# One fused Perceiver layer stack: first loads split, side work of the context branches moved, masked attention and convolution rewritten, filler matmuls added

**Profiler page.** The page is one execution under the profiler, slowest core; times in us unless marked ns, Lnnn a source line. Parts: engine busy times, 40 slices in busy tenths (PEclk is TensorE's granted clock), DMA queues, the critical chain, the costliest instruction groups (busy, mean ns, idle before and its releaser), DMA issues.

```text
span 336.1 us, 5302 instructions
## 1 busy us (share of the span) xinstructions
PE 264.8 (79%) x1982; PEld 198.5 (59%) x1982; DVE 197.8 (59%) x564; ACT 114.3 (34%) x284; POOL 42.1 (13%) x36
## 2 busy tenths in 40 slices
PE   0599996558959998379799999986898166765997
PEld 0247554457735556258786777875797025554996
DVE  1258886564767786743826775422376653843585
ACT  1069894003405434213144454413221011610221
POOL 3010000000029000000040006430000500001000
PEclk9999999759999999659999999998799769975999
DMA  7999970000000000000081000045002000000000
GB/s 210 395 420 398 347 316 2 2 0 2 1 0 0 2 3 0 3 0 0 2 309 65 2 3 0 3 141 233 2 0 81 31 0 2 0 0 0 2 1 10
DMA packets 3609, 25.11 MB, mean 75 GB/s; under 512 B 448, under 2 KB 832, under 8 KB 1824
## 3 DMA queue, kind: packets, MB, share of 16 engines
q1 hardware_dynamic: 3584, 24.77, 19.6%
HBM read 24.70 MB, written 0.07 MB: 74 GB/s over the span
## 4 chain that ended last, share of the span: by engine, by line
PE 67%; DVE 19%; ACT 6%; issue 3%; DMA 3%; POOL 1%; SPq 0%; DVEq 0%; ACTq 0%; POOLq 0%
PE bank L725 13%; PE bank L914 8%; PE bank L925 5%; PE bank L741 5%; PE bank L791 4%; PE bank L658 4%; PE bank L667 3%; PE bank L1042 3%; DMA ctxT<-in_ctxT 3%; PE bank L673 3%; PE bank L753 2%; PE bank L1019 1%; DVE xn L1610 1%; PE bank L684 1%; PE bank L1125 1%
## 5 line engine op out<-in xcount | busy, mean ns | idle before, releaser
L725 PE MATMUL bank<-big_b,big_a 128*128 128x512 f32 x64 | 36.3, 653 | 3.9 <-DVE big_a L1207 2.3
L741 PEld LDWEIGHTS bank<-early,probs 128*128 128x128 f32 x192 | 23.7, 141 | 24.1 <-issue 19.8
L500 ACT ACTIVATE probs<-bank,negmax 128x512 f32<-128x512 f32 x32 | 22.0, 687 | 36.0 <-DVE negmax L1253 36.0
L385 POOL TENSOR_TENSOR nw<-nw,minus_half 128x1 f32<-128x1 f32 x13 | 7.2, 551 | 192.6 <-DVE nw L1180 153.2
L741 PE MATMUL bank<-early,probs 128*128 128x128 f32 x192 | 28.9, 273 | 1.4 <-ACT kv L509 1.1
L1253 DVE TENSOR_REDUCE negmax<-bank 128x1 f32<-128x512 f32 x32 | 22.1, 691 | 11.2 <-PE bank L725 10.5
L1436 DVE SCALAR_TENSOR_TENSOR act_a<-probsT,bank 128x256 f32<-128x256 f32 (+2 forms) x24 | 13.3, 552 | 22.0 <-ACT probsT L544 21.9
L658 PE MATMUL bank<-early 128*128 128x128 f32 x132 | 20.6, 317 | 2.4 <-DVE x L1453 0.4
L544 ACT ACTIVATE probsT<-bank 128x256 f32<-128x256 f32 (+2 forms) x24 | 11.6, 489 | 31.5 <-PE bank L914 31.5
L914 PE MATMUL bank<-xnT,f_w 128*128 128x128 f32 x160 | 20.5, 278 | 0.8 <-DVE big_a L1445 0.8
L658 PEld LDWEIGHTS bank<-early 128*128 128x128 f32 x132 | 18.2, 165 | 4.0 <-DVE x L1720 0.7
(11 more groups left out here) (357 smaller groups left out, 530.4 us busy)
## 6 DMA issues: line engine op xcount, KB each, us to landing
f_w<-in_f_w SPq DMA_DIRECT2D x3, 1024.0 KB, 19.7
late<-in_late SPq DMA_DIRECT2D x1, 2970.5 KB, 17.5
f_w<-in_f_w SPq DMA_DIRECT2D x1, 2048.0 KB, 24.1
f_w<-in_f_wg SPq DMA_DIRECT2D x1, 2048.0 KB, 8.1
f_w<-in_f_wd SPq DMA_DIRECT2D x2, 1024.0 KB, 8.1
f_wg<-in_f_wg SPq DMA_DIRECT2D x1, 1536.0 KB, 29.3
f_wu<-in_f_wu SPq DMA_DIRECT2D x1, 1536.0 KB, 28.6
f_wd<-in_f_wd SPq DMA_DIRECT2D x1, 1536.0 KB, 30.9
```

The lines of the kernel that those rows point to most:

```text
L500: act.activation(probs[:, i % 2, :], src, ACT.Exp, bias=negmax[:, i:i + 1], accum_out=den[:, i:i + 1]).then_inc(probs_ready, 1)
L725: pe.matmul(banks[i % 2][:, :], q, keys, start=True, stop=True).then_inc(scores_in_psum, 1)
L741: ins = pe.transpose(banks[2 + i % 2][:, c * 128:(c + 1) * 128], probs[:, i % 2, c * 128:(c + 1) * 128], ident)
```

**Timings so far.**

| what | value |
|---|---|
| time, median of 3 runs | 340.29 us (339.97 to 342.56) |
| the profiled execution: its own time, span | 338.01 us, 336.1 us |
| busy PE, PE weight loads, DVE, ACT, POOL | 79%, 59%, 59%, 34%, 13% |
| chain that ended last, share by engine | PE 67%, DVE 19%, ACT 6%, issue 3%, DMA 3%, POOL 1% |
| mean granted TensorE clock | 0.914 of full speed |
| linear attention, 59 to 76 us: PE busy, granted clock | 9.96 of 17.00 us, 0.61 |
| causal attention, 134 to 152 us | 10.35 of 18.00 us, 0.62 |
| LSTM, 222 to 237.5 us | 11.21 of 15.50 us, 0.86 |
| masked attention, 258 to 284 us | 12.75 of 26.00 us, 0.80 |
| state space, 284 to 308 us | 14.96 of 24.00 us, 0.79 |

**Reference program.**

```python
x = x + L0_xattn(layernorm(x), ctx)     # 16 heads, clip, softmax over 512 keys
x = x + L0_attn(layernorm(x))           # causal linear attention, relu features
x = x + L0_ffn(layernorm(x))            # 8 experts, top 2, relu
x = x + L1_xattn(layernorm(x), ctx)
x = x + L1_attn(layernorm(x))           # causal softmax attention, RoPE
x = x + L1_ffn(layernorm(x))
x = x + L2_xattn(layernorm(x), ctx)     # 16 heads of 64
x = x + L2_attn(layernorm(x))           # LSTM over the 4 batch entries
x = x + L2_ffn(layernorm(x))
x = x + L3_xattn(ctx, layernorm(x), mask)   # 2 heads, keys = 512 context rows + 32 latents
x = x + L3_attn(layernorm(x))           # state-space block
x = x + L3_ffn(layernorm(x))
# L3_xattn, its core
xn, ln = layernorm(ctx, g, b), layernorm(latents, g, b)
kv = concat([xn @ Wkv.T, ln @ Wlkv.T], axis=1)
attn = einsum(rmsnorm(q) * SCALE, rmsnorm(k))
attn = softmax(where(full_mask, attn, -max))
# L3_attn, its core
xBC = silu(depthwise_conv(xBC, conv_w, 7 taps) + conv_b)
y = scan(state * exp(A dt) + x B, C)
```

**Modification.** The first loads are cut so that x, the first 401 columns of the small weights and the context of the first batch entry come first, the rest behind them, and later loads wait for these. PE runs twelve matmuls on a zeroed tile before any data is there. Values and keys of layer 1 move from the first feed-forward into the linear attention, the layer-3 keys and values into the causal attention, as side work between the steps of the attention; sums of squares of the context move from DVE to ScalarE activations. In the masked attention the mask is added by matmuls with the identity into PSUM, the scores no longer wait for the normalisation of q, and the division comes after the product with the values. All four groups of channels are convolved on PE; the tap products double on POOL and are cut into pieces, and they start later. The two decay matrices go through one exponential. `fill` puts identity transposes into the LSTM, the masked attention and the state-space block; `keep_warm` has nine instead of twelve, three more behind the transpose.

```diff
-            sp.dma_start(early[:, :], dram["early"]).then_inc(load["early"], 16)
             sp.dma_start(x[:, :], dram["x"]).then_inc(load["x"], 16)
-            sp.dma_start(ctxT[0:DC, :], dram["ctxT"]).then_inc(load["ctxT"], 16)
+            sp.dma_start(early[:, 0:n_first], dram["early"][:, 0:n_first]).then_inc(load["early_first"], 16)
+            sp.dma_start(ctxT[0:DC, 0:SK], dram["ctxT"][:, 0:SK]).then_inc(load["ctxT_first"], 16)
+            sp.dma_start(early[:, n_first:n_early], dram["early"][:, n_first:n_early]).then_inc(load["early_rest"], 16)
+            sp.dma_start(ctxT[0:DC, SK:B * SK], dram["ctxT"][:, SK:B * SK]).then_inc(load["ctxT_rest"], 16)
+            sp.wait_ge(load["early_rest"], 16)
+            sp.wait_ge(load["ctxT_rest"], 16)
+            sp.dma_start(rows[:, :], dram["rows"].partition_broadcast(128)).then_inc(load["rows"], 16)
...
-            sp.dma_start(rows[:, :], dram["rows"].partition_broadcast(128)).then_inc(load["rows"], 16)
...
-            sp.dma_start(taps, dram["taps"].partition_broadcast(128)).then_inc(load["taps"], 16)
+            sp.dma_start(taps_bc, dram["taps"].partition_broadcast(128)).then_inc(load["taps"], 16)
+            sp.dma_start(taps_x, dram["taps_x"].partition_broadcast(128)).then_inc(load["taps_x"], 16)
...
+            def multiply_taps(tapped, a, first, last):
+                for k in range(first, last):
+                    ins = pool.tensor_tensor(tapped[:, k, :], tapped[:, k, :], w("m_in", 128, a, a + 256), ALU.mult)
+                return ins
+
+            pool.wait_ge(c3_dve, 9)
             pool.wait_ge(load["taps"], 16)
-            pool.tensor_tensor(tapped, taps, w("m_in", 128, 512, 768).unsqueeze(1).to_broadcast([128, TAPS, 256]),
-                               ALU.mult).then_inc(tapped_ready, 1)
+            multiply_taps(tapped_bc, 512, 0, TAPS).then_inc(tapped_ready, 1)
+            pool.wait_ge(load["taps_x"], 16)
+            multiply_taps(tapped_x, 256, 0, 2)
             rstd(12)
+            pool.wait_ge(xn_ready, 10)
...
-                        if e in (2, 3):
-                            context_values(e, 7)
-                        elif e >= 4:
-                            context_keys(1, e - 4, 7)
+                        context3_squares(e, e + 1)
...
+                for b in range(B):
+                    context_values(b, SIDE_BANK[b])
+                for b in range(B):
+                    context_keys(1, b, SIDE_BANK[B + b])
...
+            def context3_squares(first, last):
+                for k in range(first, last):
+                    if k == 0:
+                        act.wait_ge(mean3_ready, 1)
+                    else:
+                        act.wait_ge(var3_ready, k)
+                    act.activation(squares3, ctxk[:, k, :], ACT.Square, bias=mean3[:, k:k + 1],
+                                   accum_out=var3[:, k:k + 1]).then_inc(var3_ready, 1)
...
+            def fill(n, bank=7):
+
+                for _ in range(n):
+                    pe.transpose(banks[bank][:, 0:T], ident, ident)
...
+                for _ in range(KEEP_WARM_LATE):
+                    pe.transpose(banks[2][:, 0:T], ident, ident)
...
+                    if layer == 0 and e == 4:
+                        pe.wait_ge(cw_ready, 1)
+                        pe.transpose(banks[7][0:8, 0:T], cw[:, :], ident).then_inc(cwT_in_psum, 1)
+                    if layer == 0 and e == 5:
+                        pe.wait_ge(cwT_ready, 1)
+                        pe.matmul(banks[7][:, 256:256 + D], cwT[:, :], w("f0_b2", 8), start=True, stop=True).then_inc(cwT_in_psum, 1)
...
-                    if layer == 0 and 2 <= e < E:
-
...
-                if layer == 0:
-                    pe.wait_ge(cw_ready, 1)
...
                     ins.then_inc(mix_pe, 1)
+                pe.wait_ge(mix_act, act0)
+                side(1)
+                side(2)
                 pe.wait_ge(mix_dve, dve0 + shifted + 2)
-                pe.wait_ge(mix_act, act0)
+                pe.wait_ge(mix_act, act0 + shifted)
...
+                side(3)
+                side(4)
                 pe.wait_ge(mix_dve, dve0 + shifted + 3)
                 pe.transpose(banks[7][:, 0:T], inverse[:, :, :].rearrange("p g n -> p (g n)"), ident).then_inc(mix_pe, 1)
+                side(5)
...
+                def side(i):
+
+                    if 2 <= i < B + 2:
+                        pe.wait_ge(v_ready, B + i - 1)
+                    elif i >= B + 2:
+                        pe.wait_ge(keys_ready, i - 1)
+                    if i < B:
+                        context_values(1, i, SIDE_BANK[i])
+                    else:
+                        context_keys(1, i - B, SIDE_BANK[i])
+
+                token_attention(0, 1, 0, side)
+                pe.wait_ge(keys_ready, 6)
                 pe.matmul(banks[2][:, 0:D], oT[:, :], w("a_wo"), start=True, stop=True).then_inc(mix_pe, 1)
+                side(6)
+                side(7)
 
...
-                token_attention(LIN_DVE, 2, HG)
+                token_attention(LIN_DVE, 2, HG, context3_kv)
+                pe.wait_ge(c3_act, 4 + 6)
                 pe.matmul(banks[2][:, 0:D], oT[:, :], w("r_wo"), start=True, stop=True).then_inc(mix_pe, 1)
+                context3_kv(6)
+                context3_kv(7)
...
+                fill(7)
...
+                def masked(h):
+
+                    pe.matmul(banks[3 + 2 * h][:, :], ident, mask_add, start=True, stop=False, skip_group_check=True)
+                    pe.matmul(banks[4 + 2 * h][:, 0:T], ident, w("batch_add"), start=True, stop=False, skip_group_check=True)
+
+                pe.wait_ge(x_ready, 9)
+                pe.wait_ge(pool_set, SET_L3)
+                masked(0)
                 pe.wait_ge(c3_dve, 3)
                 pe.transpose(banks[7][:, 0:T], z2[:, :], ident).then_inc(q_in_psum, 1)
+                masked(1)
...
-                        pe.matmul(banks[3 + h][b * S:(b + 1) * S, :], q3bd[:, h, b * S:(b + 1) * S],
-                                  k3T[:, b * SK:(b + 1) * SK], start=True, stop=True)
-                    pe.matmul(banks[5 + h][:, 0:T], q3bd[:, h, :], kl3T, start=True, stop=True).then_inc(c3_pe, 1)
+                        pe.matmul(banks[3 + 2 * h][b * S:(b + 1) * S, :], q3bd[:, h, b * S:(b + 1) * S],
+                                  k3T[:, b * SK:(b + 1) * SK], start=False, stop=True, skip_group_check=True)
+                fill(7)
+                pe.wait_ge(c3_dve, 6)
+                pe.transpose(banks[2][:, 0:T], z2[:, :], ident).then_inc(c3_pe, 1)
+                pe.wait_ge(c3_dve, 7)
                 for h in range(H3):
...
-                pe.wait_ge(c3_dve, 9)
-                pe.transpose(banks[5][:, 0:T], inverse[:, :, :].rearrange("p g n -> p (g n)"), ident).then_inc(c3_pe, 1)
-                pe.wait_ge(c3_act, 20)
-                pe.wait_ge(c3_dve, 10)
-
...
+                    pe.matmul(banks[4 + 2 * h][:, 0:T], q3bd[:, h, :], kl3T, start=False, stop=True,
+                              skip_group_check=True).then_inc(c3_pe, 1)
+                fill(14)
...
-                pe.wait_ge(c3_dve, 11)
+                fill(3, 1)
+                pe.wait_ge(c3_dve, 12)
+                pe.transpose(banks[4][:, 0:T], xn[:, :], ident).then_inc(c3_pe, 1)
+                pe.wait_ge(c3_act, 23)
                 pe.matmul(banks[0][:, 0:D], oT[:, :], w("x3_wo"), start=True, stop=True).then_inc(y_full, 1)
...
+                def convolve(bank, j, tapped):
+                    for k in range(TAPS):
+                        ins = pe.matmul(bank[:, j * T:(j + 1) * T], tapped[:, k, j * 128:(j + 1) * 128], xpad[:, :, k:k + S],
+                                        start=False, stop=k == TAPS - 1, skip_group_check=True)
+                    return ins
...
+                pe.matmul(banks[6][:, 256:264], xnT[:, :], w("m_in", 128, 768, 776), start=True, stop=True).then_inc(mix_pe, 1)
+                pe.wait_ge(mix_act, a + 1)
                 pe.wait_ge(tapped_ready, 1)
-                pe.wait_ge(mix_act, CAU_ACT + 2 * B + 1)
-                for j in range(2):
-                    for k in range(TAPS):
-                        ins = pe.matmul(banks[4][:, j * T:(j + 1) * T], tapped[:, k, j * 128:(j + 1) * 128], xpad[:, :, k:k + S],
-                                        start=k == 0, stop=k == TAPS - 1)
-                ins.then_inc(mix_pe, 1)
+                convolve(banks[4], 0, tapped_bc)
+                convolve(banks[4], 1, tapped_bc).then_inc(mix_pe, 1)
                 pe.matmul(banks[1][:, 0:256], xnT[:, :], w("m_in", 128, 0, 256), start=True, stop=True).then_inc(mix_pe, 1)
+                pe.wait_ge(tapped_ready, 2)
+                convolve(banks[0], 0, tapped_x)
...
-                    pe.matmul(banks[2 + i][:, :], w(name), big_a[:, i * 512:i * 512 + 512], start=True, stop=True).then_inc(mix_pe, 1)
-                pe.wait_ge(mix_dve, d + 5)
```

(122 more changed lines are left out.)

342 lines of the change are left out of this document (160 added, 182 removed).

**After the run.** Faster: a run takes 11.1% less time than it did.

The changed kernel takes 302.11 us (median, 301.93 to 304.85) against 340.13 us of the kernel before beside it: ratio 0.889, interval 0.883 to 0.895, 38 us less. The profiled execution is the slowest of its runs, 304.85 us; its span is 302.6 us at a mean granted clock of 0.961 (before 0.914).

A forecast was written before the change was run, and what follows sets the result against it. The prediction took the kernel as one serial chain of sublayers, bounded by what stands on it. Its terms summed to 34 us, less 3 us taken back: 340.3 - 31 = 309 us, 300 to 320 in 8 of 10 cases.

The forecast's parts named there:

- terms for work: Savings forecast along the serial chain: start 8 us, side work 13, masked attention 8, state space 3.
- terms for the clock: Better clock in thin stages and shorter warm-up, 2 us; warm passes at the start were counted in its 8 us.
- Start: Kernel start: data at about 6 us instead of 10.59, plus warm passes; 8 us saved.
- About as much again: Kernel start: warm passes save about as much as the earlier data; 8 us for both.
- Side work: Linear attention, first feed-forward, layer-3 keys and values: 18.4 us leave the chain, 13 us counted because some delays the attentions.
- Masked attention: Later tap products remove DVE's 4.04 us stall; mask additions, q normalisation and turned inverse leave the chain: 8 us together.
- State space: State-space block: DVE taps leave the chain, PE gets twice the convolution, the 3.67 us product halves; 3 us saved.
- Clock 2 us: Thin stages and warm-up: better clock and shorter warm-up save 2 us.
- 3 us taken back: Whole chain: side work and fillers that delay a critical matmul cost 3 us of the 34 us sum.
- The rival: Whole kernel: added work delays critical steps at low clock, second convolution half adds 4 us: 345 us; slower by over 1%: 0.03.

**Why the prediction was right, and where its terms were off.**

The forecast was 309 us, 300 to 320; the kernel takes 302.11 against 340.13. The direction and the main mechanism were right, the split between work and clock was not. **The main cause is work that left the serial chain: waits for the first loads, keys and values between stages, a DVE operation stalled behind POOL. The change without any of its fillers (the dummy PE operations) takes 317.03 us, 23 us less than those 340.13 us and 19 us less than the 336 us of the kernel before beside that variant. The other 14.9 us come with the fillers, which raise TensorE's granted clock (mean 0.914 without, 0.961 with them). They need the rest of the change: put into the kernel before by themselves, without the warm-up at the start, they bring 1.0%, some 3.5 us.**

The forecast's terms for work come to about 25 us (8, 13, 8 and 3, less about 4 for the warm passes counted at the start, less the 3 taken back), against 19 to 23 measured; its terms for the clock come to about 6 (2, and those 4), against 14.9. The two errors point in opposite directions, so that the total came out as near as it did is partly luck.

- *Start, forecast 8 us by data at about 6 us and warm passes.* Right: the first useful matmul starts at 5.24 us instead of 10.59, and the stage is 9.4 us shorter. The split of the loads carries it: with whole loads and the warm-up the stage takes 59.06 us, against 59.08 before. PE then stands idle for 5.76 us behind its warm-up, and two passes take 2.04 us as if there had been none. With split loads and no warm-up the kernel takes 306.0 us, so the warm-up is worth 3.9 us there (3.0 by the length of the stage). "About as much again" for warm passes was somewhat high: 5.35 us of the gain are earlier data.
- *Side work, forecast 13 of 18.4 us.* Layer 1: linear attention and feed-forward 0 fall from 34.72 to 27.76 us, 7.0. But 4.1 of this goes with the fillers: without them the attention is 17.87 us long at clock 0.62 and the pair 31.85, a gain of 2.9. The work that leaves the feed-forward delays the attention when the clock is low. This move was not undone by itself. Layer 3: putting it back costs 4.5 us. In the profiled execution the three stages concerned (causal attention, feed-forward 1, third context attention) gain only 2.2 us, 3.9 in another with the same code there, since the causal attention runs at clock 0.79 and grew by 3.3; without fillers it ran at 1.00 and the three stages gained 6.75. In all about 9 to 11.5 us, a little under the forecast.
- *Masked attention, forecast 8 us, of which about 4 the DVE stall.* Right, 9.4 us. Putting the tap product back in one early piece makes DVE's operation 4.05 us long again and costs 5.9 us, because PE idles 3.54 us behind it and its next passes take about twice as long (fourteen in 3.19 us, not 1.69; granted clock 0.54 instead of 1.00). This stall of another engine cost one and a half times its length. The other 3.5 of the 9.4 us (25.09 against the 21.59 with the product put back) are left for the rewriting of masks and normalisation and for the fillers there; the rewriting was not undone by itself.
- *State space, forecast 3 us.* It was 3.1 us (24.54 to 21.48), but not by the work alone, as the forecast had it. Without fillers the block takes 25.20 us at clock 0.70, though with only five dummy transposes ahead of it in place of twelve; the kernel before with the fillers alone takes 24.44 at 0.86; both together take 21.48 at 0.92. Neither the rewritten work nor the fillers brought the gain alone.
- *Clock 2 us, and 3 us taken back for work standing ahead of critical steps.* The 2 us are the term that was furthest off. Fillers are worth 14.9 us, 3.9 of it the start, which the start's term held. The forecast expected a better clock in the thin stages only. But feed-forward 2 takes 19.88 us with fillers ahead of it and 23.14 without: the stage behind a thin stage pays too, since without them its clock stays at 0.50 for its first 7 us. The 3 us taken back did come in one place (the causal attention, 14.95 us before and 18.26 after; 14.72 with the layer-3 work put back), and far more came in elsewhere.

The rival, in which the stages lose what they gained at a low clock and the kernel takes 345 us, has a true half: without fillers linear attention and state space do lose 4.0 and 0.7 us against before. The rest of the change outweighs that even then: the kernel as a whole is 19 to 23 us faster.

What remains open: why the clock falls in the causal attention in the four profiled executions with fillers and layer-3 work (0.79 to 0.81) and not in the one without fillers, where PE's passes up to the fall take the same times; which of the removed waits lets the fillers pay; and how the 14.9 us divide among the single fillers. None of this was tried.

**What to carry to other kernels.**

Price dummy operations meant to hold TensorE's clock in the kernel as it will be, not as it was: here they brought 1% in the old kernel, and taking them out of the new one cost some 11 us besides the warm-up. Let a warm-up end when the data arrive; 5.8 us of idle time behind it made this one worthless. Where PE lives in a chain of small steps, count a stall of DVE at more than its length (here 5.9 us for 3.8), and read the granted clock of the stage behind it as well. Before reading a stage's difference as an effect, compare that stage in variants that don't touch it: here such lengths moved by up to 1.6 us with the clock.

**What the runs showed of the hardware.**

- A DVE operation on 128 elements with two operands in SBUF takes 0.29 us, or 4.05 us when a POOL product of 1792 elements (3.97 us) has started 0.07 us before it. The Trainium skill, page "SBUF — State Buffer", section "SBUF: two separate sides", states that a VectorE operation with two inputs in SBUF and a GpSimd operation that reads SBUF take their shared ports as an exclusive lock, which the first to start holds for the whole instruction; the trace agrees, since DVE's operation ends 0.15 us after POOL's. Beside a piece of such a product (two take 1.50 us) a DVE operation that takes 0.28 us otherwise takes 0.81. In the changed kernel the seven pieces (4.84 us) stand later, and no DVE operation with both operands in SBUF stands beside them in that stage; so there the placement shows no stall, and what the cutting alone would do was not tried.
- Two passes of 512 columns take 2.04 or 2.05 us, or 1.02 us, at one point of the program, by what PE did just before: twelve matmuls up to the passes (1.02), nothing at all (2.05), or the same matmuls and then 5.76 us of idling (2.04). In the last case the granted clock is 0.50 during the passes, the lower of its two levels, 1.2 and 2.4 GHz, and 1.00 from 24 us on. In the second the records show 1.00 all the same, so there the level can be told from the lengths alone.
- A POOL operation that nothing waits for can delay one on the chain. After the change a memset stands ahead of the layer norm's small power operation on POOL in the second context attention (start us, us, engine, line, operation):

```profile
76.97 1.81 POOL L410 MEMSET f_w<- 128x2048 f32 x1 [12.14 <-PE psum L979]
...
78.86 0.55 POOL L402 TENSOR_TENSOR nw<-nw,minus_half 128x1 f32<-128x1 f32 x1
```

The power starts 1.38 us after the first operation of the layer norm, where it was 0.85 us before the change. The stage is 0.94 us longer than before here, and 0.58 in three variants with a granted clock of 1.00 in it (0.96 here); that the memset is the reason for the 0.5 us is read from the trace alone and wasn't tried.
